# A hybrid attention and expert kernel: the band writes of local attention move from SyncE's to ScalarE's DMA queue, and the order of the program is planned anew

## The chip, the cores and the metric

The kernel runs on one core of a Trainium2 chip. The metric is the device time of one execution in microseconds (us). Three runs of the kernel before took 1734.58, 1738.28 and 1737.67 us, median 1737.67 us.

The engines are named as in the profile: PE (TensorE, matmuls and transposes), PEld (its weight loads), DVE (VectorE), ACT (ScalarE), POOL (GpSimd), SP (SyncE). Each runs its own list of instructions in order and waits for the others by semaphores. In the kernel before all transfers are started by SP.

## The reference

Eight sequences of 512 rows by 256 columns go through four residual blocks. Cut to what matters:

```
x = x + local_attention(layernorm(x))     # 16 heads of 16; each row looks 0..40, 96, 128 and 384 rows back
x = x + experts(layernorm(x))             # sigmoid, router, 8 small experts, 2 kept by weight, sigmoid, layernorm
x = x + causal_attention(layernorm(x))    # 16 heads of 16, all earlier rows
x = x + experts(layernorm(x))             # the same weights again

# local attention, with the offsets 0..40, 128, 96, 384
idx = t - offset
scores = einsum('bhtd,bhtjd->bhtj', q, k[idx] * (1 + scale_embed)) / 4 + pos_bias      # idx < 0 masked
attn = softmax(scores)
out = einsum('bhtj,bhtjd->bhtd', attn, v[idx]) * if_gain                               # then @ w_out
```

## The kernel before, in words

One call treats one sequence in one block. A0 to A7 are the calls of local attention, B0 to B7 those of causal attention, F0 to F15 those of the experts. Attention runs in the order A0, A1, B0, A2, B1, A3, ... B5, A7, B6, B7, and F0 to F15 follow in the same order, each one call behind, so that at any time an attention call, the next one and an expert call are interleaved. F with an even number from 2 to 12 stands beside the end of a local call, F with an odd number beside a causal call. "Phases" are the steps of a call.

Local attention (A). The layer norm is taken (DVE, with a power on POOL), transposed (phase turn, PE, L1551) and projected (qk, v). DVE multiplies queries with shifted keys in 24 sets (prod, L1306), PE adds the products up per head (L1625, L1632) and ACT copies the sums out (sT). Then for each of four tiles of 128 rows: PE turns the scores (tS, L1600), DVE takes the maxima off (L1262, L1265), ACT takes the exponential in place (p, L1091). The first 41 of 44 columns of that tile, the near ones, go to a band buffer in DRAM (write, 128 pieces of 2624 bytes, 328 KB) and come back as a wider block in which each row is shifted by its number (read, 1344 KB, L909). PE turns the band (pA, L1645, and pB, L1654), multiplies with the values (oT, L1665, L1670), turns back (on, L1576), DVE divides and adds the far columns' part that POOL made (L1273 to L1279), and PE turns again and projects (oNT, L1586; pr, L1543 with oNT).

The read of tile i waits for the landing of the write of tile i, and from the third tile on for PE's last pA and pB of the tile before the last. The read of the first tile is planned behind the second tile's exponential.

Causal attention (B). The projections are split into three bfloat16 parts, stacked through DRAM, and raw scores are formed head by head (S, L1697) for the row maxima (DVE, L1361). The maxima are turned (mT, L1683) and sent through DRAM. Then for each of four groups of four heads, eleven fills of turned scores (ST, L1709 and L1713) are turned into weights by ACT's exponential (L1135), and four steps of PV (L1732) add up the output, which ACT copies out (oT, L1141). on, oNT and pr follow as above, with L1381, L1386 and L1388 on DVE.

Experts (F). turn (L1551 on arena_F), four projections (enc, L1543 on arena_F), cont, router (rh, lg), 16 hidden tiles (hid, L1543 on cont_hi and cont_lo, relu on ACT at L1168), gates turned and spread (gT, gb), four expert outputs (eo, L1806; DVE weights and adds them at L1446 and L1451), c2s (L1543 on arena_F, tanh on ACT at L1185), two halves of dec (L1821), tanh (L1190), a second layer norm and the closing sum (L1468, L1473).

What sets the order. Nothing is scheduled by hand. Functions such as `local_phases` list each phase with its engine, an assumed duration and what it needs. `ordered()` plays these lists through once at build time: it always takes the block that can start first by the assumed durations, and between blocks that start in the same tick (`TICK`) the one with the larger urgency, which is `PULL` of its kind, plus `CALL_PULL` of its call, minus `DEPTH` times the length of the chain behind it. From that come one list per engine and the PSUM banks. The emitted programs follow the lists; waits are by semaphore, so that a wrong duration makes a worse order and nothing else. A change of any assumed duration, or of `TICK`, `DEPTH`, `PULL` or `CALL_PULL`, can therefore move instructions of all engines in the whole program.

The numbers of the lines of the kernel after differ from these: from SP's program on they are 6 to 8 lower, and 1 higher behind ACT's new function.

Of the kernel before, what the change touches and what calls it, by code (L numbers as in the profile page):

```python
# [7 lines left out]
P = 128  # L8
NB, T, D = 8, 512, 256
TT = T // P  # L10
KD = D // P
H, HD = 16, 16
# [5 lines left out]
NEAR = 41  # L18
# [130 lines left out]
def local_phases():  # L149

    p = Phases()
# [12 lines left out]
    for q, of in enumerate(SETS):  # L164
        hf, g, _, r = PRODUCTS[of[0]]
# [10 lines left out]
    for kind, i in TILES:  # L176
# [4 lines left out]
        elif kind == "p":  # L181
            p.put(("p", i), ("ACT", 0.68, ("tS", i, "DVE")))
            p.put(("write", i), ("SP", 0.4, ("p", i, "ACT")), ("DMA", 2.6))
            if i > 0:
                for k in (0, 1) if i == 1 else (i,):
                    p.put(("read", k), ("SP", 0.4, ("write", k, "DMA"),
                                        *([("pA", k - 2, 3, "PE")] if k >= 2 else []),
                                        *([("pB", k - 2, 1, "PE")] if k >= 3 else [])), ("DMA", 7.0))
            p.put(("far", i), ("POOL", (0.62, 2.12, 2.12, 3.63)[i], ("p", i, "ACT"), ("shift", "DMA"),
# [141 lines left out]
def calls():  # L331
# [18 lines left out]
LOAD, CLOCK = 0.1, 1.0  # L350
TICK, DEPTH = 0.02, 1.55

PULL = {
    ("A", "DVE"): {"prod": 3430, "on": 470, "pB": 170},
    ("A", "PE"): {"tS": 780, "on": 990, "oNT": 350},
    ("B", "ACT"): {"mT": -1390, "ST": -2340},
    ("B", "DVE"): {"qk": 280, "S": -80, "on": -680},
    ("B", "PE"): {"turn": 1070, "qk": 2960, "S": 4290, "mT": 130, "ST": 1930, "oNT": 1020, "pr": 170},
    ("F", "ACT"): {"gexp": -20},
    ("F", "DVE"): {"stats": 1490, "xn": -150, "cont": -1470, "lg": -300, "gates": -810},  # L360
    ("F", "PE"): {"turn": -620, "hid": 316, "eo": 1710, "dec": 10230},
}
CALL_PULL = {
# [3 lines left out]
    "setup": [0],  # L367
# [250 lines left out]
PARITY = ("_even", "_odd")  # L618
# [25 lines left out]
def build(nc, x_dram, kept_dram, setup_dram, out_dram):  # L644
    fp32, bf16, fp32r = mybir.dt.float32, mybir.dt.bfloat16, mybir.dt.float32r
    ACT = mybir.ActivationFunctionType
# [7 lines left out]
    with ctx:  # L654
# [88 lines left out]
        cont = part(T, "F", at=0)  # L743
# [57 lines left out]
        def nth(u, name, k):  # L801

            return sem[u.stage][name], u.nth * SIGNALS[u.stage][name] + k
# [68 lines left out]
        def _(sp):  # L872
# [18 lines left out]

            def write_band(u, k):

                sp.wait_ge(*SETTLED)
                sp.wait_ge(*nth(u, "pa_ready", k + 1))
                dst = band_dram[k, :].rearrange("(t r) -> t r", t=P)[:, 0:NEAR * H]
                sp.dma_start(dst, p_nat[:, k % 2, 0:NEAR, :].rearrange("p j h -> p (j h)")
                             ).then_inc(sem["A"]["band_written" + PARITY[k % 2]], 16)

            def read_band(u, k):  # L900
# [11 lines left out]
            def local_attention(u, name):  # L912
                if name == "shift":
# [13 lines left out]
                    sp.wait_ge(setup_band, TT * 16)  # L927
                elif name[0] == "write":
                    write_band(u, name[1])
                else:  # L930
                    read_band(u, name[1])
# [120 lines left out]
        def _(act):  # L1052
# [4 lines left out]
            def read_xnT(u, norm, k):  # L1057
                act.wait_ge(*bank_full(u, ("xnT", k)))
                ps, read = place(u, ("xnT", k))
                nc.scalar.copy(norm.xnT[:, k, :], ps[:]).then_inc(read, 1)  # L1060

            def read_oNT(u, i):
# [3 lines left out]
                               ).then_inc(read, 1)  # L1066

            def local_attention(u, name):
                kind, i = name[0:2]
                if kind == "turn":  # L1070
                    read_xnT(u, norms["AB"], i)
                elif kind == "qk":
                    act.wait_ge(*bank_full(u, name))
# [836 lines left out]
```

## Time and profile before

| | |
|---|---|
| timed runs, median (lowest to highest) | 1737.67 us (1734.58 to 1738.28) |
| profiled execution: own time, span of its trace | 1734.03 us, 1731.9 us |
| PE busy | 1580.9 us, 91% |
| DVE busy | 1282.0 us, 74% |
| ACT busy | 787.8 us, 45% |
| DMA queue of SP, share of the 16 engines' time | 23.3% |

The profile is of one execution. An engine counts as busy while it computes; instructions that only wait or start a transfer do not count. A timeline row has the start, the duration, the engine, the line of the kernel, what is written from what, and the number of instructions merged into the row; brackets at its end hold the idle time just before it and what ended that. An engine's waits are listed with the one that ended them, so the last of several causes is seen.

### The profile page before, as it was taken

The page shows a single profiled execution, that of the slowest core. Times are in us where ns is not written, and L with a number is a line of the kernel's source. Part 1 is how long each engine was busy: PE and PEld are TensorE (multiplying, and loading weights), DVE is VectorE, ACT ScalarE, POOL GpSimd, SP SyncE. Part 2 cuts the span into 40 slices and gives each one's busy share as a digit, 9 for nine tenths or more (in the row PEclk, how much of TensorE's full clock was granted, in tenths as well). Part 3 has the DMA queues.
Part 4 walks back from the last instruction along what each step waited for, and adds up shares of the span by engine and source line. Part 5 has one row for each costly group of instructions (what it writes and reads, how often), then busy time and mean ns, then how long its engine had stood idle before and what let it go on. Part 6 is the DMA issues. An engine that isn't in the chain of part 4 may idle for free. (4 is left out here: it accounts for less than half of the span.)

```text
span 1731.9 us, 28223 instructions
## 1 busy us (share of the span) xinstructions
PE 1580.9 (91%) x10560; PEld 882.0 (51%) x10560; DVE 1282.0 (74%) x3138; ACT 787.8 (45%) x1474; POOL 141.6 (8%) x155
## 2 busy tenths in 40 slices
PE   6599899999999999999999999999989998997976
PEld 2164465546555465554654556454655546454533
DVE  7969757896569966798767976699666996746633
ACT  1134346445364544644355353644536444552633
POOL 1010110101101020000101011010200001000000
PEclk9899999999999999999999999999999999998989
DMA  9230440014301161022500244001520216013000
GB/s 318 79 121 1 159 148 2 16 73 172 86 3 39 50 219 40 2 87 86 172 2 15 75 141 117 2 16 74 184 75 3 74 50 207 5 39 111 3 13 13
DMA packets 50261, 133.96 MB, mean 77 GB/s; under 512 B 6256, under 2 KB 22576, under 8 KB 45520
## 3 DMA queue, kind: packets, MB, share of 16 engines
q1 hardware_dynamic: 50128, 132.16, 23.3%
q8 instruction: 87, 1.43, 0.3%
q14 instruction: 46, 0.38, 0.1%
HBM read 80.99 MB, written 46.04 MB: 73 GB/s over the span
## 5 line engine op out<-in xcount | busy, mean ns | idle before, releaser
L1306 DVE TENSOR_TENSOR arena_AB<-qT,kT 128x2048 f32<-128x2048 f32 (+3 forms) x240 | 400.1, 1719 | 11.9 <-PE bank L1625 5.5
L1361 DVE CUSTOM_DVE_ANT_0 bank<-bank,causal_b 128x512 f32<-128x512 f32 (+3 forms) x512 | 234.1, 525 | 105.4 <-PE bank L1697 104.9
L1543 PE MATMUL bank<-arena_F,kept 128*128 128x512 f32 x512 | 235.6, 609 | 7.2 <-DVE arena_F L1451 4.8
L1625 PE MATMUL bank<-arena_AB,slot_w 128*32 128x512 f32 x1408 | 198.1, 612 | 32.6 <-DVE arena_AB L1306 31.4
L1135 ACT ACTIVATE arena_AB<-bank 128x512 f32<-128x512 f32 (+1 forms) x352 | 167.0, 585 | 70.2 <-PE bank L1713 69.8
L1168 ACT ACTIVATE arena_F<-bank,kept 128x512 f32<-128x512 f32 x256 | 159.0, 688 | 20.0 <-PE bank L1543 17.7
L1543 PEld LDWEIGHTS bank<-arena_F,kept 128*128 128x128 f32 x512 | 96.5, 195 | 124.7 <-issue 113.1
L1543 PE MATMUL bank<-cont_hi,by_cont 128*128 128x512 f32 (+1 forms) x272 | 115.9, 426 | 9.6 <-DVE arena_AB L1361 6.5
L1821 PE MATMUL bank<-kept,arena_F 128*128 128x256 f32 x512 | 117.0, 382 | 7.1 <-ACT arena_F L1185 6.6
L1543 PE MATMUL bank<-xnT,kept 128*128 128x512 f32 x256 | 120.0, 622 | 2.2 <-ACT xnT L1060 1.5
L1806 PE MATMUL bank<-arena_F,kept 128*64 128x512 f32 x512 | 120.5, 602 | 0.4 <-ACT arena_F L1181 0.2
L1001 POOL TENSOR_TENSOR rstd_F<-var_eps_F,minus_half 128x4 f32<-128x4 f32 x32 | 40.2, 1256 | 973.8 <-DVE var_eps_F L1236 973.8
L1821 PEld LDWEIGHTS bank<-kept,arena_F 128*128 128x128 f32 x512 | 95.2, 190 | 26.5 <-ACT arena_F L1185 10.4
L1459 DVE TENSOR_TENSOR arena_F<-bank,kept 128x512 f32<-128x512 f32 x32 | 22.1, 691 | 116.8 <-PE bank L1821 116.8
L1543 PE MATMUL bank<-cont_lo,by_cont 128*128 128x512 f32 (+1 forms) x272 | 107.1, 394 | 0.0
L1709 PE MATMUL bank<-arena_AB 99*128 99x256 bf16 (+3 forms) x512 | 103.8, 301 | 0.2
L1625 PEld LDWEIGHTS bank<-arena_AB,slot_w 128*32 128x32 f32 x1408 | 35.2, 109 | 133.6 <-DVE arena_AB L1306 69.6
L1732 PE MATMUL bank<-arena_AB,V_b 128*32 128x512 f32 (+3 forms) x1024 | 87.1, 441 | 10.4 <-ACT arena_AB L1135 8.8
L1697 PE MATMUL bank<-arena_AB 96*128 96x512 bf16 (+3 forms) x512 | 89.3, 310 | 7.4 <-DMA arena_AB<-ones_b 4.1
L1713 PE MATMUL bank<-causal_T,ident_b 128*128 128x128 bf16 (+2 forms) x352 | 86.0, 244 | 0.0
L1543 PEld LDWEIGHTS bank<-xnT,kept 128*128 128x128 f32 x256 | 50.7, 202 | 60.6 <-issue 56.5
L1152 ACT ACTIVATE arena_F<-bank,half_enc_b 128x512 f32<-128x512 f32 x64 | 44.0, 687 | 79.9 <-PE bank L1543 79.9
(186 smaller groups left out, 2359.9 us busy)
## 6 DMA issues: line engine op xcount, KB each, us to landing
arena_AB<-band SPq DMA_DIRECT2D x32, 1344.0 KB, 6.6
arena_AB<-stacks SPq DMA_DIRECT2D x64, 384.0 KB
stacks<-arena_AB SPq DMA_DIRECT2D x48, 256.0 KB, 2.6
band<-arena_AB SPq DMA_DIRECT2D x32, 328.0 KB, 3.9
stacks<-xnT SPq DMA_DIRECT2D x32, 256.0 KB, 2.6
band<-kT SPq DMA_DIRECT2D x4, 1352.0 KB, 23.1
stacks<-xn SPq DMA_DIRECT2D x16, 256.0 KB, 3.0
kept<-kept_pack SPq DMA_DIRECT2D x1, 3765.0 KB, 18.8
```

Of the source, the lines that this page charges most:

```text
L1135: nc.scalar.activation(p_T[:, n % RS, cols[0]:cols[-1] + 1, 0:w], ps[:, 0:len(cols) * w].rearrange("p (c q) -> p c q", c=len(cols)), ACT.E ...
L1168: nc.scalar.activation(hid[:, n % RH, :], ps[:], ACT.Relu, bias=c("be1", n, 1)).then_inc(read, 1)
L1306: ins = nc.vector.tensor_tensor(prod[SET_AT[i]][:, col:col + c, :], qT[:, hf, :].unsqueeze(1).broadcast_to([P, c, T]), k, ALU.mult)
L1361: ins = nc.vector.tensor_tensor_reduce(out=s, in0=s, in1=causal[:, (TT - 1 - i) * P:T], scale=-1.0, scalar=BIG, op0=ALU.add, op1=ALU.min, ...
L1543: ins = nc.tensor.matmul(out(ps), w, x, start=n == 0, stop=n == len(pairs) - 1)
L1625: ins = nc.tensor.matmul(ps[HS * col:HS * (col + 1), :], slot_w[:, slot(n), :], prod[SET_AT[i]][:, col, :], start=r == 0, stop=False, skip ...
L1697: ins = nc.tensor.matmul(ps[:, at:at + (i + 1) * P], stacks[0:K, h // 4, 0, h % 4, i * P:(i + 1) * P], stacks[0:K, h // 4, 1, h % 4, 0:(i ...
L1709: nc.tensor.matmul(ps[:, at * w:(at + 1) * w], stacks[0:K + 3, g, 1, col, k * P:(k + 1) * P], stacks[0:K + 3, g, 0, col, k * P:T], start=a ...
L1713: ins = nc.tensor.matmul(ps[:, 0:number * w].rearrange("p (c q) -> p c q", c=number)[:, :, 0:P], ident_b[:], causal_T[:].unsqueeze(1).broa ...
L1732: ins = nc.tensor.matmul(ps_o[HS * col:HS * (col + 1), k * P:T], V_b[:, k, columns_of(4 * g + col)], p_T[:, n % RS, col, 0:w], start=k == ...
L1806: ins = nc.tensor.matmul(ps[M * e:M * (e + 1), :], we2[:, 2 * n + e, k, :], hid[:, (4 * n + 2 * e + k) % RH, :], start=k == 0, stop=k == 1)
L1821: ins = nc.tensor.matmul(ps[:, i * D:(i + 1) * D], t_moe[:, k, at:at + P], dec_w[:, k, :], start=k == 0, stop=k == KF - 1)
```

## The change

The function that starts a band write is taken out of SP's program and put into ACT's. ACT waits for its own exponential's semaphore and then starts the transfer on its own queue. In `local_phases` the phase write now belongs to ACT with 0.6 us in place of SP with 0.4 us; the assumed landings of the writes change from 2.6 us to 2.4 or 3.2 us by tile, those of the reads from 7.0 us to 6.6, 8.3, 6.0 and 6.5 us. `TICK`, `DEPTH` and all of `PULL` and `CALL_PULL` have new values.

```diff
-            p.put(("write", i), ("SP", 0.4, ("p", i, "ACT")), ("DMA", 2.6))
+            p.put(("write", i), ("ACT", 0.6, ("p", i, "ACT")), ("DMA", (2.4, 2.4, 3.2, 3.2)[i]))
...
-                                        *([("pB", k - 2, 1, "PE")] if k >= 3 else [])), ("DMA", 7.0))
+                                        *([("pB", k - 2, 1, "PE")] if k >= 3 else [])), ("DMA", (6.6, 8.3, 6.0, 6.5)[k]))
...
-TICK, DEPTH = 0.02, 1.55
+TICK, DEPTH = 0.04, 0.62
...
-    ("A", "PE"): {"tS": 780, "on": 990, "oNT": 350},
+    ("A", "ACT"): {"write": 620, "oNT": -720},
...
-            def write_band(u, k):
-
-                sp.wait_ge(*SETTLED)
-                sp.wait_ge(*nth(u, "pa_ready", k + 1))
-                dst = band_dram[k, :].rearrange("(t r) -> t r", t=P)[:, 0:NEAR * H]
-                sp.dma_start(dst, p_nat[:, k % 2, 0:NEAR, :].rearrange("p j h -> p (j h)")
-                             ).then_inc(sem["A"]["band_written" + PARITY[k % 2]], 16)
...
-                elif name[0] == "write":
-                    write_band(u, name[1])
...
+            def write_band(u, i):
+                act.wait_ge(setup_band, TT * 16)
+                act.wait_ge(*nth(u, "pa_ready", i + 1))
+                dst = band_dram[i, :].rearrange("(t r) -> t r", t=P)[:, 0:NEAR * H]
+                nc.scalar.dma_start(dst, p_nat[:, i % 2, 0:NEAR, :].rearrange("p j h -> p (j h)")
+                                    ).then_inc(sem["A"]["band_written" + PARITY[i % 2]], 16)
...
+                elif kind == "write":
+                    write_band(u, i)
```

The first place is ACT's list at the end of local call A4, beside expert call F6. L1091 (L1092 after) is the exponential of a tile, L1185 (L1186) the tanh of c2s, L1097 (L1098) the copy of a turned band, the DMA row the band write. Before:

```order
L1091 ACTIVATE arena_AB<-arena_AB 128x704
L1168 ACTIVATE arena_F<-bank,kept 128x512
L1091 ACTIVATE arena_AB<-arena_AB 128x704
L1185 ACTIVATE arena_F<-bank,half_c2s_b 128x512
L1091 ACTIVATE arena_AB<-arena_AB 128x704
L1185 ACTIVATE arena_F<-bank,half_c2s_b 128x512 x3
L1091 ACTIVATE arena_AB<-arena_AB 128x704
L1097 COPY arena_AB<-bank 128x512 x4
```

And after:

```order
L1092 ACTIVATE arena_AB<-arena_AB 128x704
L1064 DMA band<-arena_AB 128x656
L1092 ACTIVATE arena_AB<-arena_AB 128x704
L1064 DMA band<-arena_AB 128x656
L1186 ACTIVATE arena_F<-bank,half_c2s_b 128x512 x2
L1092 ACTIVATE arena_AB<-arena_AB 128x704
L1186 ACTIVATE arena_F<-bank,half_c2s_b 128x512 x2
L1064 DMA band<-arena_AB 128x656
L1092 ACTIVATE arena_AB<-arena_AB 128x704
L1064 DMA band<-arena_AB 128x656
L1098 COPY arena_AB<-bank 128x512 x4
```

Two writes stand ahead of the first c2s tanh, the third behind two such tanh, the fourth behind the last exponential.

The second place is PE's list a little earlier in the same calls, with the PSUM banks' numbers: L1543 on cont_lo (L1544 after) is the end of a hidden tile, L1806 (L1807) the expert outputs, L1600 (L1601) the turned scores of the tiles, four rows to a tile, and L1543 on arena_F (L1544) the first c2s. Before:

```order
L1543 MATMUL bank1<-cont_lo,by_cont 128x512
L1806 MATMUL bank5<-arena_F,kept 64x512 x4
L1806 MATMUL bank6<-arena_F,kept 64x512 x4
L1600 MATMUL bank0<-kept,arena_AB 128x128 x2
L1600 MATMUL bank0<-kept,arena_AB 128x96
L1600 MATMUL bank7<-kept,arena_AB 128x128 x2
L1600 MATMUL bank7<-kept,arena_AB 128x96
L1600 MATMUL bank4<-kept,arena_AB 128x128 x2
L1600 MATMUL bank4<-kept,arena_AB 128x96
L1600 MATMUL bank1<-kept,arena_AB 128x128 x2
L1600 MATMUL bank1<-kept,arena_AB 128x96
L1543 MATMUL bank2<-arena_F,kept 128x512
```

And after:

```order
L1601 MATMUL bank3<-kept,arena_AB 128x128 x2
L1601 MATMUL bank3<-kept,arena_AB 128x96
L1601 MATMUL bank1<-kept,arena_AB 128x128 x2
L1601 MATMUL bank1<-kept,arena_AB 128x96
L1807 MATMUL bank5<-arena_F,kept 64x512 x4
L1807 MATMUL bank7<-arena_F,kept 64x512 x4
L1601 MATMUL bank4<-kept,arena_AB 128x128 x2
L1601 MATMUL bank4<-kept,arena_AB 128x96
L1601 MATMUL bank6<-kept,arena_AB 128x128 x2
L1601 MATMUL bank6<-kept,arena_AB 128x96
L1544 MATMUL bank0<-arena_F,kept 128x512
```

Before, two of the four tiles are turned ahead of three hidden tiles and the expert outputs, and two behind; after, all hidden tiles come first, three tiles are turned ahead of the expert outputs and one behind. Calls F4, F6, F8, F10 and F12 are moved in this way; F2 stood so already.

The third place is PE's list from the end of B6 to the start of F14. L1576 (L1577) is on, L1586 (L1587) oNT, L1543 on oNT (L1544) pr, L1543 on xnT and L1564 (L1544, L1565) the projections of B7, L1551 on arena_F (L1552) the turn of F14. Before:

```order
L1564 MATMUL bank<-kept,xnT 128x256 x8
L1576 MATMUL bank<-kept,arena_AB 128x128 x8
L1586 MATMUL bank<-kept,oN 128x128 x2
L1576 MATMUL bank<-kept,arena_AB 128x128 x4
L1543 MATMUL bank<-kept,oNT 128x256 x2
L1586 MATMUL bank<-kept,oN 128x128 x4
L1576 MATMUL bank<-kept,arena_AB 128x128 x4
L1543 MATMUL bank<-kept,oNT 128x256 x4
L1586 MATMUL bank<-kept,oN 128x128 x2
L1543 MATMUL bank<-kept,oNT 128x256 x2
L1551 MATMUL bank<-kept,arena_F 128x128 x8
```

And after:

```order
L1544 MATMUL bank<-xnT,kept 128x512 x2
L1577 MATMUL bank<-kept,arena_AB 128x128 x8
L1544 MATMUL bank<-xnT,kept 128x512 x6
L1565 MATMUL bank<-kept,xnT 128x256 x8
L1587 MATMUL bank<-kept,oN 128x128 x4
L1577 MATMUL bank<-kept,arena_AB 128x128 x8
L1544 MATMUL bank<-kept,oNT 128x256 x4
L1587 MATMUL bank<-kept,oN 128x128 x4
L1544 MATMUL bank<-kept,oNT 128x256 x4
L1552 MATMUL bank<-kept,arena_F 128x128 x8
```

After, three of the four projections of B7 and its values stand between on and oNT of B6. In both lists nothing stands between B6's last pr and the turn of F14.

## Rows read from the trace of the kernel before

**Rows 1.** The page: busy time, share of the span and instructions by engine.

```profile
PE 1580.9 (91%) x10560; PEld 882.0 (51%) x10560; DVE 1282.0 (74%) x3138; ACT 787.8 (45%) x1474; POOL 141.6 (8%) x155
```

**Rows 2.** Windows, from F8's turn to F10's, F10's to F12's.

```profile
970.40:1176.80 206.40, 196.99 (x1325) 109.77 (x1324) 160.92 (x393) 97.89 (x184) 19.05 (x18) 0.98 0.23 73
1176.80:1378.50 201.70, 192.07 (x1313) 108.11 (x1312) 155.50 (x385) 97.89 (x184) 17.04 (x18) 1.00 0.23 75
```

**Rows 3.** Timeline of SP's queue, end of A4: the first two reads.

```profile
812.87 3.43 SPq L909 DMA_DIRECT2D arena_AB<-band  x2
```

**Rows 4.** The line of the band writes: duration of an issue, landing.

```profile
L897 SPq DMA_DIRECT2D band<-arena_AB x32: 319/320/363, 78.2 to 1432.1; - x32
...
DMA to landing us min/median/max: 2.2/3.9/8.4
```

**Rows 5.** Timeline of ACT, end of A4 beside F6.

```profile
815.96 0.69 ACT L1185 ACTIVATE arena_F<-bank,half_c2s_b 128x512 f32<-128x512 f32 x1 [3.74 <-PE bank L1543]
...
823.78 1.07 ACT L1097 COPY arena_AB<-bank 128x512 f32<-128x512 f32 x2 [3.76 <-PE bank L1645]
```

**Rows 6.** Timeline of all engines, first tile of A1: exponential, write, read, pA.

```profile
193.06 0.79 ACT L1091 ACTIVATE arena_AB<-arena_AB 128x704 f32<-128x704 f32 x1 [1.32 <-DVE arena_AB L1265]
...
193.94 2.30 SPq L897 DMA_DIRECT2D band<-arena_AB  x2
...
196.33 2.40 SPq L909 DMA_DIRECT2D arena_AB<-band  x2
...
202.56 0.66 PE L1645 MATMUL bank<-kept,arena_AB 128*128 128x128 f32 x2 [5.74 <-issue]
```

**Rows 7.** Timeline of PE, F6 and A4: last gb, c2s, first pA.

```profile
805.56 0.38 PE L1543 MATMUL bank<-gT,pair_sel 128*128 128x512 bf16 x1
...
814.80 3.70 PE L1543 MATMUL bank<-arena_F,kept 128*128 128x512 f32 x8 [0.25 <-DVE arena_F L1451]
...
823.14 1.97 PE L1645 MATMUL bank<-kept,arena_AB 128*128 128x128 f32 x16
```

**Rows 8.** Timeline of PE, F2 and A2: the same three.

```profile
395.25 0.38 PE L1543 MATMUL bank<-gT,pair_sel 128*128 128x512 bf16 x1
...
405.56 3.70 PE L1543 MATMUL bank<-arena_F,kept 128*128 128x512 f32 x8 [1.35 <-DVE arena_F L1451]
...
413.90 0.27 PE L1645 MATMUL bank<-kept,arena_AB 128*128 128x128 f32 x1
```

**Rows 9.** Waits of PE, 459 to 1470 us: total, times, longest.

```profile
PE bank L1625 <- DVE arena_AB L1306: 8.3, 18, 0.8
...
PE bank L1732 <- ACT arena_AB L1135: 5.2, 11, 0.6
```

**Rows 10.** Waits of PE, 200 to 459 us.

```profile
PE bank L1625 <- DVE arena_AB L1306: 2.3, 2, 2.1
...
PE bank L1543 <- ACT xnT L1060: 0.8, 1, 0.8
```

**Rows 11.** Timeline of PE, B6's outputs and F14's turn.

```profile
1561.06 0.44 PE L1586 MATMUL bank<-kept,oN 128*128 128x128 f32 x2 [3.01 <-DVE oN L1381]
...
1574.71 1.97 PE L1551 MATMUL bank<-kept,arena_F 128*128 128x128 f32 x8 [5.61 <-DVE arena_F L1248]
```

**Rows 12.** Chain that ended last, B7's exponentials: start, duration, instructions merged.

```profile
1642.46 2.60 ACT arena_AB L1135 x6
```

**Rows 13.** Windows, B7's last two groups of heads.

```profile
1640.00:1657.00 17.00, 13.77 (x137) 6.07 (x137) 5.98 (x19) 12.40 (x27) 1.01 (x1) 1.00 0.10 32
```

**Rows 14.** Timeline of all engines: B1's last pr, F4's xn, F4's turn.

```profile
549.67 1.97 PE L1543 MATMUL bank<-kept,oNT 128*128 128x256 f32 x8
551.48 7.03 PE L1543 MATMUL bank<-xnT,kept 128*128 128x512 f32 x16
...
558.64 1.37 DVE L1248 TENSOR_SCALAR arena_F<-x_second,mv_F,rstd_F 128x256 f32<-128x256 f32 x4
...
561.80 0.38 PE L1551 MATMUL bank<-kept,arena_F 128*128 128x128 f32 x2
```

More of the change, by code:

```diff
@@ L350 @@
 LOAD, CLOCK = 0.1, 1.0
-TICK, DEPTH = 0.02, 1.55
+TICK, DEPTH = 0.04, 0.62
 PULL = {
-    ("A", "DVE"): {"prod": 3430, "on": 470, "pB": 170},
-    ("A", "PE"): {"tS": 780, "on": 990, "oNT": 350},
[L356 to L361, printed above, removed]
+    ("A", "ACT"): {"write": 620, "oNT": -720},
[5 rows of a table added]
+    ("F", "ACT"): {"hid": 950},
+    ("F", "DVE"): {"xn": -760, "cont": -2950, "lg": -570, "gates": -80, "eo": -780},
+    ("F", "PE"): {"turn": -1360, "hid": 420, "eo": 190, "dec": 10220},
+    ("setup", "DVE"): {"scaled": 1030},
 }
 CALL_PULL = {
[3 rows of a table removed]
[3 rows of a table added]
     "setup": [0],
```

11 rows, old and new, of tables (CALL_PULL, PULL) are left out of this document.

## The prediction

> **What bounds the kernel now.** I read the table of engines first, then windows over whole periods, then the waits of PE, and last the timelines at the places where the order is moved. The table [rows 1] shows PE busy for 1580.9 of 1731.9 us; DVE follows with 74%, ACT with 45%. Two periods in the middle (an attention call of each kind, two expert calls) take 206.40 and 201.70 us with PE busy for 196.99 and 192.07 [rows 2], so some 10 us of each period are PE's idle time, in pieces of 0.3 to 6 us. PE's own work is not touched by the change. What it can move is that idle time, and what the order lets stand beside it.
>
> The path of the band shows itself best where nothing covers it, in the first tile of A1 [rows 6]: the exponential ends at 193.06 + 0.79 = 193.85, SP begins the write at 193.94, the read begins at 196.33, the first pA runs at 202.56, and PE has then been idle for 5.74 us. So write to read takes 2.4 us, read to pA 6.2 us, and between exponential and write there are 0.09 us: SP is not late. In the other local calls the band is covered. In A4 the reads begin at 812.87 [rows 3], so at 6.2 us the first has landed at 819.1, while PE comes to its first pA at 823.14 after c2s and dec of F6 [rows 7]; 4.0 us are to spare. That end of a local call is set by the expert call beside it.
>
> **The writes on ACT: 0 us.** There are 32, and one issue takes SP 0.32 us, at most 0.363 [rows 4]. No row of before shows ACT starting a transfer. ACT has idle time where they fall: 3.74 us before the first tanh of c2s and 3.76 us before the copies of pA [rows 5], and by the new list two writes stand in each stretch (the third behind two tanh, so that one waits behind some 1.4 us of tanh at 0.69). Queued behind a write on ACT are the next exponential, the tanh of c2s (dec waits for it) and the copies of pA (oT waits for them); two issues of 0.32 us against 3.7 us of idle time delay none of them. If no cover held, 32 x 0.363 = 11.6 us would be added. On the other side, 0.09 us cannot shrink to much: at the uncovered A1, and at A0, a write that began at once would give 0.2 us in all; a read no longer queued behind the second write on one queue could give more, at most the 328 of 1344 KB that the write is of the read's traffic, 328 / 1344 x 6.2 = 1.5 us. I take 0, nearest to the rows of A4, with ends -1.6 and +11.6.
>
> The rows of A1 show a write and then a read on one queue, 2.4 us apart. The Trainium skill, page "DMA: Bandwidth & Descriptors", section "Issuing engines are not separate DMA queues", says that transfers begun by several engines run on the same 16 DMA engines all the same, and that spreading the starts saves only the sequencer's time of starting them; by that rule the sum stays as it is. The same page's "Queues, rings and completion order" has each DMA engine alternate between the queues it has work for, packet by packet, where one queue would be served in order; by that rule the read of A1 would share time with the write of tile 1 rather than stand behind it, and the sum would be 1.5 us lower at most. No run so far shows a second queue.
>
> **The even expert calls: +5.4 us.** In F4, F6, F8, F10 and F12 the hidden tiles now all come ahead of the turned scores; F2 stood so already, and thereby shows the price. From the last spread of gates (gb) to the first pA, F6 took 823.14 - 805.56 = 17.58 us [rows 7] and F2 413.90 - 395.25 = 18.65 us [rows 8], the same work but for one tile turn. In F2 c2s waited 1.35 us for DVE's sum of the experts, in F6 0.25: with fewer turned scores behind eo, PE reaches c2s before DVE is done. 5 x 1.07 = 5.4 us. Ends: 0 if DVE, with its own order moved too, comes as early as in F6, and 5 x 1.35 = 6.8 us if the whole of F2's wait is added.
>
> **The odd halves (causal calls): -3 us.** Their order is planned anew everywhere, and what the fills of ST, PV and the product sums of the next local call wait for is the pool from which a gain can come: from F3's turn to F13's, 8.3 us in 18 waits for products and 5.2 us in 11 waits for weights [rows 9], 13.5 in all. The new order has a more regular pattern, but it interleaves the same chains of ACT and DVE, so I take about a quarter of it. Ends: -13.5 if all of it goes; +4.7, the difference that two periods of the one order show already (206.40 against 201.70), if the new pattern is the worse one.
>
> **Three single places: -2.3 us.** At A1 and B0 the second oT of A1 now stands where PE waited 0.8 us for xnT, and the wait of 2.1 us for products [rows 10] has other work ahead of it; I take the first in full and half of the second, -1.8, ends -2.9 and 0. Between B6 and B7 three projections and the values of B7 now stand where PE waited 3.01 us for DVE's oN [rows 11]; but DVE has to make the splits of those projections ahead of the outputs, and the turn of F14, for which PE waits 5.61 us, has nothing new ahead of it. Half of the 3.01: -1.5, ends -3.0 and +1.8 (one projection, 7.03 / 4 = 1.76 [rows 14], which then is no cover later). At the end, behind the last dec of F14, 29 exponential fills remain in place of 22. A fill takes ACT 2.60 / 6 = 0.43 us [rows 12], so 7 x 0.43 = 3.0 us more of a chain in which ACT is busy for 12.40 us of 17.00 and PE for 13.77 [rows 13]. Since both are nearly the bound there, I take a third, +1.0, ends 0 and +3.0.
>
> **The sum.** 0 + 5.4 - 3 - 1.8 - 1.5 + 1.0 = +0.1 us. The profiled execution took 1734.03 us, which would become 1734.1. The three runs have their median at 1737.67, 3.6 us higher, so I forecast 1738 us. About 0.2% (3.5 us) is what a measurement of this kernel can tell from no change.
>
> **Rivals.** *Faster.* The pattern of the odd halves frees PE of all the waits of rows 9. For it: 18 and 11 short waits of at most 0.8 us are what a slight change of order mends, and the new list has two sums of PV or products between fills of ST nearly throughout. Against: DVE is busy for 160.92 of 206.40 us [rows 2] and has little room to be earlier. It gives -13.5 in place of -3, so 1723.6 for the profiled execution, 1727 for the median.
>
> *Slower: the turn of the even expert call comes late.* The turn of F4 needs all of DVE's second norm, which begins when B1's last pr is done. Behind this pr stand four projections and the values of A4 as cover: it ended at 549.67 + 1.97 = 551.64, the turn ran at 561.80, 10.16 us of other work [rows 14]. DVE's chain ended at 558.64 + 1.37 = 560.01, 8.37 us after the pr. In the new list one projection (1.76 us) is moved ahead of that pr, so the cover is 10.16 - 1.76 = 8.4 us. The point from which it decides is a chain longer than 8.4 us, which is 0.03 us from what it was: any DVE work taken in ahead of the norm makes PE wait. With a set of products in DVE's way the wait could be as long as the projection that was moved, 5 x 1.76 = 8.8 us in F4 to F12: 1743 for the profiled execution, 1746 for the median. For it: there is no margin in that sum. Against: the projection ahead of pr gives DVE as much time to do other work earlier.
>
> *Slower by ACT's issues.* Two issues cover 3.74 us from 1.87 us each. At 3 us each, 2 x 1.13 us would be added at c2s in each of six calls (A2 to A7), 13.6 us in all. For it: no row shows ACT's price; against it: SP's 0.32 us for the same transfer.
>
> *The change doesn't do what it says.* "Right behind the exponential" holds for the tiles 0 and 1, and in the list of A4 not for tile 2, whose write stands behind the third and fourth tanh of c2s, at no cost, as PE's pA is not that far. Its time is the forecast's.
>
> **Chances and range.** The forecast, within 0.2%: 37%. The faster rival and smaller gains of its kind: 33%. Slower: 30%, of it the late turn 22%, ACT's issues 3%, and 5% for the upper ends of the even calls and the tail. The ends of the terms add up to -21.5 and +29.3, which don't come together; to leave out some 20%, I take the faster rival with a few us more of gain, 1722, and the late turn with the even calls' upper end and half of the odd halves' loss, 1754.
>
> **What would show it.** Right, if PE still waits about 5.7 us before A1's first pA; if c2s of F4 to F12 waits 1.1 to 1.4 us for DVE; if ACT's idle time before c2s and pA shrinks by about 0.6 us with nothing behind it later; if the wait of 3.01 us for oN is halved. Wrong, and faster, if the product and weight waits between F3 and F13 fall from 13.5 to near 0; wrong, and slower, if the turns of F4 to F12 wait for DVE's norm by more than 0.5 us each, or if a write's issue on ACT is seen above 1 us. A change of the reads' landings (6.2 us at A1) by more than 1 us would speak against the first term.

## The result, and the profile after

| | before | after |
|---|---|---|
| timed runs, median (lowest to highest) | 1737.74 us (1734.58 to 1740.11, 7 runs) | 1744.53 us (1741.77 to 1745.90, 7 runs) |
| ratio, 95% interval | | 1.004 (1.003 to 1.005) |
| profiled execution: own time, span | 1734.03, 1731.9 us | 1745.90, 1743.8 us |

The change makes the kernel 6.8 us slower, where no change was forecast. The two profiled executions stand further apart, 11.9 us, because that of before lies 3.7 us below its median and that of after 1.4 above; so the traces tell where, and the medians how much. They differ in the clock, too: the mean granted clock of the whole span was 0.977 before and 0.970 after (1 is PE's 2.4 GHz level; pieces of the span ran at 1.2 GHz).

PE works as long as before and waits longer. The table of engines of the kernel after (compare [rows 1]):

```profile
PE 1581.5 (91%) x10539; PEld 885.2 (51%) x10560; DVE 1284.6 (74%) x3138; ACT 786.4 (45%) x1474; POOL 146.1 (8%) x155
```

Most of it is lost in five stretches, each from the turn of an odd expert call (F3, F5, F7, F9, F11) to the first dec of the even call behind it. Both ends stand behind the same work of PE in both orders (for F9 the start is the first row behind turn and values, which change places), the weight loads agree in number to within one (861 in both rows below, in the count behind the second busy time), and the clock is at its full 2.4 GHz level in each of them. The windows over these five stretches, first row and sum (length, then busy time by engine, and the granted clock as the first number behind POOL's), before:

```profile
459.66:614.71 155.05, 149.85 (x863) 76.37 (x861) 125.79 (x277) 80.82 (x150) 8.47 (x7) 1.00 0.12 42
...
sum 775.69, PE 747.59 PEld 378.69 DVE 630.22 ACT 402.83 POOL 46.42; mean PE 149.52 PEld 75.74 DVE 126.04 ACT 80.57 POOL 9.28
```

and after:

```profile
459.88:616.92 157.04, 148.94 (x860) 76.34 (x861) 126.18 (x277) 80.33 (x150) 10.17 (x7) 1.00 0.12 43
...
sum 782.86, PE 742.59 PEld 379.20 DVE 630.50 ACT 400.41 POOL 50.84; mean PE 148.52 PEld 75.84 DVE 126.10 ACT 80.08 POOL 10.17
```

That is 782.86 - 775.69 = 7.2 us, about what the medians show. This sum is the finest measure here: in a kernel whose stretches are those of before it comes out again as 775.67 us (e12 below). What PE waits for between F3's turn and F13's shows two places (total, times, longest). Before, beside [rows 9]:

```profile
PE bank L1543 <- DVE arena_F L1451: 1.5, 5, 0.5
```

and after:

```profile
PE bank L1626 <- DVE arena_AB L1307: 15.6, 20, 1.4
PE bank L1544 <- DVE arena_F L1452: 7.3, 5, 1.5
...
PE bank L1733 <- ACT arena_AB L1136: 0.8, 2, 0.5
```

PV's waits for weights nearly went (5.2 to 0.8 us), but products are waited for 15.6 us in place of 8.3, and c2s waits 7.3 us for DVE's sum of the experts in place of 1.5. PE comes to the products earlier, but DVE does not to the same degree. PE's sums of the sixth set behind F3's turn, before and after:

```profile
540.90 1.06 PE L1625 MATMUL bank<-arena_AB,slot_w 128*32 128x512 f32 x8 [0.40 <-DVE arena_AB L1306]
...
536.22 1.06 PE L1626 MATMUL bank<-arena_AB,slot_w 128*32 128x512 f32 x8 [1.37 <-DVE arena_AB L1307]
```

They begin 536.22 - 459.88 = 76.34 us behind that turn in place of 540.90 - 459.66 = 81.24, and PE has waited for DVE longer. The wait at c2s is the end of the even call. PE's timeline of F6 and A4 after [rows 7]:

```profile
807.51 0.38 PE L1544 MATMUL bank<-gT,pair_sel 128*128 128x512 bf16 x1
817.83 3.70 PE L1544 MATMUL bank<-arena_F,kept 128*128 128x512 f32 x8 [1.45 <-DVE arena_F L1452]
822.47 3.71 PE L1822 MATMUL bank<-kept,arena_F 128*128 128x256 f32 x16 [0.94 <-ACT arena_F L1186]
826.01 1.97 PE L1646 MATMUL bank<-kept,arena_AB 128*128 128x128 f32 x16
```

From gb to pA: 826.01 - 807.51 = 18.50 us, where it was 17.58. ACT in the same place (compare [rows 5]). The third write stands behind the fourth tanh in ACT's list, and its start is seen 0.06 us ahead of that tanh, while the third tanh still runs:

```profile
820.43 0.78 ACT L1092 ACTIVATE arena_AB<-arena_AB 128x704 f32<-128x704 f32 x1
821.11 0.68 ACT L1186 ACTIVATE arena_F<-bank,half_c2s_b 128x512 f32<-128x512 f32 x1
821.62 0.33 ACTq L1064 DMA_DIRECT2D band<-arena_AB  x1
821.68 0.69 ACT L1186 ACTIVATE arena_F<-bank,half_c2s_b 128x512 f32<-128x512 f32 x1
```

The first tile of A1, uncovered as before [rows 6]:

```profile
192.46 0.79 ACT L1092 ACTIVATE arena_AB<-arena_AB 128x704 f32<-128x704 f32 x1 [1.32 <-DVE arena_AB L1266]
193.34 0.33 ACTq L1064 DMA_DIRECT2D band<-arena_AB  x1
...
195.60 2.57 SPq L903 DMA_DIRECT2D arena_AB<-band  x2
...
201.80 2.58 PE L1646 MATMUL bank<-kept,arena_AB 128*128 128x128 f32 x11 [5.57 <-issue]
```

The write begins 0.09 us behind the exponential's end, as from SP; read to pA takes 6.20 us (6.23 before). An issue takes ACT 0.326 us, and the writes land sooner here, median 2.6 us against 3.9 [rows 4] (the last section says why that is not put down to the queue):

```profile
L1064 ACTq DMA_DIRECT2D band<-arena_AB x32: 326/326/341, 78.4 to 1441.4; - x32
...
DMA to landing us min/median/max: 2.2/2.6/6.6
```

B6's outputs and F14's turn [rows 11]: oN is no longer waited for, the turn a little longer.

```profile
1567.81 0.60 PE L1587 MATMUL bank<-kept,oN 128*128 128x128 f32 x4
...
1580.59 1.97 PE L1552 MATMUL bank<-kept,arena_F 128*128 128x128 f32 x8 [6.90 <-DVE arena_F L1249]
```

### The profile page after: what moved, and what is told of

The parts are those of the page before. It is cut to its first block and busy times, and to the rows that moved or that the text cites. A ratio compares the mean times of both kernels' runs of the same rounds, so it can differ in the third digit from the quotient of the medians.

```text
span 1743.8 us, 28218 instructions
## 1 busy us (share of the span) xinstructions
PE 1581.5 (91%) x10539; PEld 885.2 (51%) x10560; DVE 1284.6 (74%) x3138; ACT 786.4 (45%) x1474; POOL 146.1 (8%) x155
## 5 line engine op out<-in xcount | busy, mean ns | idle before, releaser
L1544 PE MATMUL bank<-arena_F,kept 128*128 128x512 f32 x512 | 237.5, 613 | 14.1 <-DVE arena_F L1452 10.9
L1169 ACT ACTIVATE arena_F<-bank,kept 128x512 f32<-128x512 f32 x256 | 159.4, 696 | 17.8 <-PE bank L1544 15.5
L1544 PEld LDWEIGHTS bank<-arena_F,kept 128*128 128x128 f32 x512 | 97.4, 196 | 126.3 <-issue 106.0
L993 POOL TENSOR_TENSOR rstd_F<-var_eps_F,minus_half 128x4 f32<-128x4 f32 x32 | 46.2, 1442 | 988.2 <-DVE var_eps_F L1237 988.2
L1544 PE MATMUL bank<-cont_hi,by_cont 128*128 128x512 f32 (+1 forms) x272 | 114.7, 422 | 9.7 <-DVE arena_AB L1362 6.7
L1544 PE MATMUL bank<-xnT,kept 128*128 128x512 f32 x256 | 122.0, 626 | 1.4 <-issue 0.7
L1807 PE MATMUL bank<-arena_F,kept 128*64 128x512 f32 x512 | 120.2, 601 | 1.1 <-ACT arena_F L1169 0.9
L1544 PE MATMUL bank<-cont_lo,by_cont 128*128 128x512 f32 (+1 forms) x272 | 106.8, 393 | 0.0
L1544 PEld LDWEIGHTS bank<-xnT,kept 128*128 128x128 f32 x256 | 50.5, 204 | 59.0 <-issue 55.6
```

Source lines behind the costliest of these rows:

```text
L1169: nc.scalar.activation(hid[:, n % RH, :], ps[:], ACT.Relu, bias=c("be1", n, 1)).then_inc(read, 1)
L1544: ins = nc.tensor.matmul(out(ps), w, x, start=n == 0, stop=n == len(pairs) - 1)
L1807: ins = nc.tensor.matmul(ps[M * e:M * (e + 1), :], we2[:, 2 * n + e, k, :], hid[:, (4 * n + 2 * e + k) % RH, :], start=k == 0, stop=k == 1)
```

## The experiments

The first theory was that the queue costs nothing and the order everything. To take them apart, the kernels below hold the planner with both sets of tables. `ordered(OLD, "SP")` gives the lists of before and `ordered(NEW)` those of after; `spliced()` cuts both where they have done the same phases on an engine, and takes each piece from the one or the other as `take_old` says. Where lists are mixed, the PSUM banks are dealt anew; in e8 and e12 this leaves the sum within 1 us of before, and what part the banks have in e2, e3 and e9 was not taken apart. The measured medians stand beside those of before from the same chip: 1736.9 us for e1 to e4, 1737.5 for e5 to e8, 1736.3 for e9 to e12. "The sum" is that of the five stretches above, 775.69 us before.

**e1: the queue alone.**

```diff
+    was["SP"] = [x for x in was["SP"] if x not in writes]
+    for u, name in writes:
+        was["ACT"].insert(was["ACT"].index((u, ("p", name[1]))) + 1, (u, name))
...
-ORDER, FILLS = ordered()
+ORDER, FILLS = spliced(), ordered(OLD, "SP")[1]
```

> The order and the PSUM banks of the kernel before on every engine; the only edit is that ACT, and no longer SP, starts each band write, right behind its exponential. Theory (the forecast's first term, the queue itself costs nothing): 1737.7 us as before, within 3.5 us; the first pA of A1 still waits about 5.7 us. Rival (ACT's issues or a second queue are what made the changed kernel slower): 1744.5 us, with ACT's copies or tanh late behind the writes. Rival (the read of A1 no longer queues behind the second write): 1736 us, with the wait at A1 shorter by up to 1.5 us.

Measured: 1743.72 us, ratio 1.0041 (1.0029 to 1.0053). The theory falls: in the order of before, the move of 32 writes by itself costs the whole 6.8 us. The sum is 782.19 us, 6.5 more, all of it between gT and dec of the even calls (1.30 to 1.35 us in each); F2 adds 0.57. ACT's timeline at the end of A4, before:

```profile
816.83 0.79 ACT L1091 ACTIVATE arena_AB<-arena_AB 128x704 f32<-128x704 f32 x1 [0.18 <-DVE arena_AB L1265]
817.52 1.83 ACT L1185 ACTIVATE arena_F<-bank,half_c2s_b 128x512 f32<-128x512 f32 x3
```

and in e1:

```profile
820.17 0.79 ACT L1158 ACTIVATE arena_AB<-arena_AB 128x704 f32<-128x704 f32 x1 [0.18 <-DVE arena_AB L1332]
821.04 0.33 ACTq L1130 DMA_DIRECT2D band<-arena_AB  x1
821.42 1.84 ACT L1252 ACTIVATE arena_F<-bank,half_c2s_b 128x512 f32<-128x512 f32 x3 [0.46 <-ACT arena_AB L1158]
```

Before, the tanh begins 0.10 us ahead of the exponential's end. With the write between them ACT lets the exponential end, starts the write, and the tanh begins 0.46 us behind that end: 0.56 us later for a write of 0.33. PE meets this twice in a call, at the second expert output (behind the relu that stands behind write 0) and at dec:

```profile
814.45 1.94 PE L1873 MATMUL bank<-arena_F,kept 128*64 128x512 f32 x8 [0.49 <-issue]
816.32 1.44 PE L1667 MATMUL bank<-kept,arena_AB 128*128 128x128 f32 x12
818.14 3.70 PE L1610 MATMUL bank<-arena_F,kept 128*128 128x512 f32 x8 [0.38 <-DVE arena_F L1518]
823.51 3.71 PE L1888 MATMUL bank<-kept,arena_F 128*128 128x256 f32 x16 [1.67 <-ACT arena_F L1252]
```

0.49 at the output (none before), 1.67 at dec (1.10 before), and the rest at c2s. For the 0.49 the profile names no engine, but ACT's last relu ended at 814.35, 0.10 us before the output began, and it had itself waited 0.52 us behind the exponential and write 0.

**e6: the same, with writes 0 and 2 behind the relu or tanh that follow.**

```diff
+for u, name in [x for x in ORDER["ACT"] if x[1][0] == "write" and x[1][1] in (0, 2)]:
+    at = ORDER["ACT"].index((u, name))
+    ORDER["ACT"].remove((u, name))
+    while ORDER["ACT"][at][1][0] in ("hid", "c2s"):
+        at += 1
+    ORDER["ACT"].insert(at, (u, name))
```

> The order of before with the band writes on ACT, but the writes of tiles 0 and 2 stand behind the relu or tanh that follow their exponential, and no longer ahead of them; those of tiles 1 and 3 stay right behind theirs. Theory (what costs time in the queue-only kernel is that relu and tanh stand behind a write in ACT's list, 0.5 us at eo, 0.57 us at dec in a call): from gb to pA 17.4 to 17.7 us again, 1737 us. Rival (a second DMA queue, or the issue on ACT wherever it stands, costs the 6.8 us): 1743.7 us.

Measured: 1738.49 us, ratio 1.0004 (0.9996 to 1.0012), sum 775.46 us. So neither the second queue nor the issue by itself costs anything; what costs is work that PE needs behind the write in ACT's list. ACT in e6, where the write of tile 2 stands behind all three tanh in the list:

```profile
817.62 1.25 ACT L1268 ACTIVATE arena_F<-bank,half_c2s_b 128x512 f32<-128x512 f32 x2
818.70 0.33 ACTq L1146 DMA_DIRECT2D band<-arena_AB  x1
818.76 0.69 ACT L1268 ACTIVATE arena_F<-bank,half_c2s_b 128x512 f32<-128x512 f32 x1
```

The exponential that the write waits for has long ended, the issue runs beside the second tanh, and the last tanh begins 0.06 us behind the issue's start. The kernel after has its third write in the same manner, and the two tanh around its start begin 821.68 - 821.11 = 0.57 us apart.

**e7: the wait without the write.** SP starts the writes; ACT only waits for its exponential.

```diff
             def write_band(u, i):
-                act.wait_ge(setup_band, TT * 16)
                 act.wait_ge(*nth(u, "pa_ready", i + 1))
-                nc.scalar.dma_start(dst, ...)
```

> The kernel before, with the writes on SP as before; the only edit is that ACT waits for the end of each of its own 32 band exponentials, where the queue-only kernel has the write, and starts nothing. Theory (a write on ACT costs 0.57 us, 0.33 us of it the issue, the rest that ACT has to let its exponential end): 0.24 / 0.57 of the 7.2 us of the queue-only kernel, 3 us, 1740 us. Rival (the issue alone costs): 1737 us. Rival (the wait is all, and the issue hides in it): 1744 us.

Measured: 1741.20 us, ratio 1.002 (1.0009 to 1.0031). The theory's 3 us lie in the interval; the sum, 777.40 us, has 1.7, of which 0.85 are in F12's stretch alone. The tanh begins 0.03 us behind the exponential's end, 0.13 later than before, so of the 0.56 us a good fifth is the wait and the rest the issue with what surrounds it:

```profile
817.83 0.79 ACT L1165 ACTIVATE arena_AB<-arena_AB 128x704 f32<-128x704 f32 x1
818.65 1.84 ACT L1259 ACTIVATE arena_F<-bank,half_c2s_b 128x512 f32<-128x512 f32 x3
```

**e5: the changed order, writes back on SP.**

```diff
+ORDER, FILLS, WHEN = ordered(NEW)
+for u, name in [x for x in ORDER["ACT"] if x[1][0] == "write"]:
+    ORDER["ACT"].remove((u, name))
...
+    ORDER["SP"].insert(at, (u, name))
```

> The changed kernel's order and PSUM banks on PE, DVE, ACT and POOL; the only edit is that SP starts the band writes again. Theory (the changed order already keeps the writes out of the way of PE, and pays for it with the wait of 1.45 us at c2s, which hangs on DVE and the order): 1744 us, as the changed kernel, from gb to pA still 18.5 us in F4 to F12. Rival (writes on ACT cost their 7 us in any order): 1737.5 us.

Measured: 1743.38 us, ratio 1.0037 (1.0024 to 1.0049); sum 782.84 us against 782.86. In the changed order the queue costs nothing. So queue and order are two prices for the same thing, not two terms to add: the old order pays for writes on ACT, and the new one, which keeps them out of the way, pays whichever engine starts them.

**e2: even ends as before, e4: everything behind F12's dec as before**, both in the changed kernel.

```diff
+    return any(a <= t < b for a, b in (*((gt[n], dec[n] + 20.0) for n in (4, 6, 8, 10, 12)),))    # e2
+    return any(a <= t < b for a, b in ((dec[12] + 20.0, 9999.0),))                                # e4
```

> The changed kernel with one stretch of F4, F6, F8, F10 and F12 in the order of before on PE, DVE and ACT: from the turn of the gates (gT) to the last turned tile (tS) ahead of c2s, that is two tiles turned ahead of three hidden tiles and the expert outputs, and two behind. PSUM banks are dealt anew. Theory (the even ends cost what F2 showed): from the last gb to the first pA 18.5 us go back to 17.4 to 17.6 in five calls, 5.1 us in all, 1744.5 - 5.1 = 1739.4 us. Rival (what PE waits for at c2s is won or lost again before the next turn, since DVE sets that time): no change, 1744.5 us within 2 us.

> The changed kernel with everything behind the dec of F12 in the order of before on PE, DVE and ACT (B6, B7, F13 to F15). PSUM banks are dealt anew. Theory (the traces: behind dec of F12 the changed kernel loses another 2.8 us): 1741.7 us, with the wait of 3 us for oN back and the wait at F14's turn shorter. Rival (the forecast's terms for B6 to B7 and the tail, -1.5 and +1.0 us): 1745 us.

e2: 1748.14 us, ratio 1.0065 (1.0052 to 1.0077), not faster but slower than the changed kernel. With e1 the reason for the missing gain is plain: the old ends bring back the writes ahead of relu and tanh (dec waits 1.47 to 1.67 us again), 18.74 to 19.01 us from gb to pA in F4 to F12. That explains 1.5 us; the sum is 783.44 us, 0.6 more, and what makes up the rest of the 3.6 us stays open. The profiled execution can't show it: it is the fastest of the five, 1744.83 us at a granted clock of 0.976, and the other four took 1747.7 to 1749.0 us at 0.971 to 0.973. e4: 1743.82 us, 1.0042 (1.0029 to 1.0055), the same as the changed kernel within the intervals.

**e3: odd halves as before in the changed kernel, e8: new odd halves in the kernel before, e9: new even ends in the kernel before.** In e8 and e9 SP starts the writes.

```diff
+    return any(a <= t < b for a, b in (*((dec[n - 1] + 20.0, gt[n + 1]) for n in (3, 5, 7, 9, 11)),))         # e3
+    return not any(a <= t < b for a, b in (*((dec[n - 1] + 20.0, gt[n + 1]) for n in (3, 5, 7, 9, 11)),))     # e8
+    return not any(a <= t < b for a, b in (*((gt[n], dec[n] + 20.0) for n in (4, 6, 8, 10, 12)),))            # e9
```

> The changed kernel with the odd halves in the order of before on PE, DVE and ACT: from behind the dec of F2, F4, F6, F8 and F10 to the turned gates of the even call that follows the odd one (F4 to F12). PSUM banks are dealt anew. Theory (the traces: from the odd call's turn to the even call's turn the changed kernel is 8.5 us longer in the five odd halves, of which some 5 us are products that stand ahead of the even call's turn only after the change): the odd halves lost 3 to 4 us, so 1744.5 - 3.5 = 1741 us, and the waits for products fall from 15.6 to about 8 us while those for weights rise from 0.8 to 5. Rival (the forecast's third term, the new odd halves gain 3 us): 1747.5 us.

> The kernel before with the writes on SP and its order, but in the odd halves (from behind the dec of F2, F4, F6, F8 and F10 to the turned gates of F4 to F12) the order of the changed kernel on PE, DVE and ACT. PSUM banks are dealt anew. Theory (the changed kernel with the old odd halves took 4.4 us longer, so the new ones gain that): 1736.9 - 4.4 = 1732.5 us. Rival (the profiles of before and after, in which the new odd halves are 3 to 4 us longer, were right and the 4.4 us came from the banks dealt anew): 1740.5 us.

> The kernel before with the writes on SP and its order, but with the changed kernel's order at the ends of F4, F6, F8, F10 and F12 on PE, DVE and ACT (from the turned gates to the last turned tile). PSUM banks are dealt anew. Theory (the forecast's second term, and the 18.5 us from gb to pA that the changed kernel also has with its writes on SP): + 5.1 us, 1742.6 us. Rival (the order of the ends costs nothing by itself, and the changed kernel is slower by its odd halves): 1737.5 us.

e3: 1748.90 us, 1.0069 (1.0056 to 1.0083); e8: 1739.26, 1.0006 (0.9997 to 1.0015); e9: 1746.67, 1.0053 (1.0038 to 1.0067). e8 is the clean one, since it has no new ends and no writes on ACT. Its sum:

```profile
sum 776.64, PE 742.20 PEld 378.85 DVE 629.37 ACT 400.53 POOL 52.29; mean PE 148.44 PEld 75.77 DVE 125.87 ACT 80.11 POOL 10.46
```

and its wait for products from 459 to 1472 us:

```profile
PE bank L1709 <- DVE arena_AB L1390: 15.5, 20, 1.4
```

The new odd halves cost 776.64 - 775.69 = 0.95 us, as timed (-0.5 to +2.6), and gain neither 3 nor 4.4. (The 8.5 us in the expectation of e3 were read between turns that do not stand behind the same work.) The 15.5 us of waits for products are theirs, not the queue's. e3 and e9 show that the halves don't add up: in e9 the sum is 786.39 us, 10.7 more than before, though from gb to pA it has the 18.48 to 18.67 us that were expected (5.4 us in five calls). The other 5 us are lost ahead of gb, where PE waits for product sets 21 and 22 (12.6 us of waits for products in all, 8.3 before); the old odd halves leave one product more to be done behind the even call's turn than the new ends count on. In F6 of e9 (none of the two waits is in e8):

```profile
801.83 1.06 PE L1709 MATMUL bank<-arena_AB,slot_w 128*32 128x512 f32 x6 [0.25 <-DVE arena_AB L1390]
...
805.22 1.06 PE L1709 MATMUL bank<-arena_AB,slot_w 128*32 128x512 f32 x6 [0.46 <-DVE arena_AB L1390]
```

e3 has the same seam (sum 786.17, 3.3 more than the changed kernel). So of the 7.2 us of the changed kernel, 0.95 are the odd halves', and the new ends add 782.84 - 776.64 = 6.2 to them.

**e10 and e11: what in the new ends costs time.** Two edits of PE's list alone, in the kernel before.

```diff
+    pe.remove((a, ("tS", 2)))                             # e10: tile 2 ahead of the expert outputs
+    pe.insert(pe.index((u, ("eo", 2))), (a, ("tS", 2)))
...
+    for i in (0, 1):
+        pe.remove((a, ("tS", i)))
+    at = pe.index((u, ("eo", 2)))                         # e11: tiles 0 and 1 behind all hidden tiles
+    pe[at:at] = [(a, ("tS", 0)), (a, ("tS", 1))]
```

> The kernel before, writes on SP; the only edit is that PE turns tile 2 ahead of the expert outputs of F4, F6, F8, F10 and F12 and no longer behind them, so that one tile stands between them and c2s in place of two. Theory (c2s waits for DVE's sum of the experts, which begins with the expert outputs): outputs and sum come one tile turn later, 0.6 us in each call, so from gb to pA 18.0 to 18.2 us, 3 us in all, 1740.5 us. Rival (DVE is held up by the maxima of tiles 0 and 1 alone, which stay early here): 1737.5 us.

> The kernel before, writes on SP; the only edit is that PE turns tiles 0 and 1 behind all hidden tiles of F4, F6, F8, F10 and F12 and no longer ahead of three of them; two tiles still stand behind the expert outputs. Theory (DVE takes the maxima of tiles 0 and 1 off ahead of its sum of the experts in its list, so the sum comes as much later as these tiles are turned, three hidden tiles or 1.4 us): from gb to pA 18.7 to 19.0 us, 6.8 us in all, 1744.3 us. Rival (only the cover behind the expert outputs counts, which is as before): 1737.5 us.

e10: 1742.08 us, 1.0030 (1.0020 to 1.0041); e11: 1742.85 us, 1.0034 (1.0022 to 1.0047). Both theories hold in size by the sums, 779.38 (+3.7) and 781.95 (+6.3), and from gb to pA, 18.07 to 18.58 and 18.74 to 18.91 us. The timed runs of e10 have more than its theory's 3 us, 5.8 (3.5 to 7.1), and where the rest lies was not found. In e10 c2s waits:

```profile
818.66 3.70 PE L1627 MATMUL bank<-arena_F,kept 128*128 128x512 f32 x8 [0.99 <-DVE arena_F L1535]
```

In e11 the reason given was wrong, though. PE's waits stand at the expert outputs, for ACT:

```profile
813.95 1.94 PE L1892 MATMUL bank<-arena_F,kept 128*64 128x512 f32 x8 [1.11 <-ACT arena_F L1254]
817.66 3.70 PE L1629 MATMUL bank<-arena_F,kept 128*128 128x512 f32 x8 [0.40 <-DVE arena_F L1537]
```

The exponential of tile 0 stands ahead of the last relu in ACT's list; when the tile is turned late, relu waits behind an exponential that waits for DVE:

```profile
812.33 0.79 ACT L1177 ACTIVATE arena_AB<-arena_AB 128x704 f32<-128x704 f32 x1 [1.42 <-DVE arena_AB L1351]
813.03 0.67 ACT L1254 ACTIVATE arena_F<-bank,kept 128x512 f32<-128x512 f32 x1
```

The changed kernel has all relus ahead of the exponentials, and so meets the same lateness at DVE's sum instead (1.45 us at c2s).

**e12: the new end alone**, in the kernel before, writes on SP.

```diff
+    return not any(a <= t < b for a, b in ((dec[12] + 20.0, 9999.0),))
```

> The kernel before with the writes on SP and its order up to the dec of F12, and the changed kernel's order behind it (B6, B7, F13 to F15) on PE, DVE and ACT. PSUM banks are dealt anew. Theory (the stretches of the traces: F13's turn to F14's is 3.4 us shorter, dec of F14 to F15's turn 6.6 us longer, 2.7 us lost in all): 1740.2 us. Rival (the forecast's terms, -1.5 us for B6 to B7 and +1.0 us for the tail): 1737 us.

Measured: 1736.79 us, ratio 1.0001 (0.9992 to 1.0011): no change, as the forecast's terms had it. From F12's dec to the end of the span the two first profiles stand 2.7 us apart (1743.8 - 1440.59 against 1731.9 - 1431.38), and the timed runs don't bear that out. The granted clock there was 0.95 in the profile before and 0.93 in that after, which may account for the 2.7 us (0.02 of 303 us of PE's time is 6 us, an estimate):

```profile
1431.38:1731.90 300.52, 254.07 (x1606) 148.97 (x1606) 163.65 (x558) 136.13 (x264) 13.61 (x16) 0.95 0.17 53
...
1440.59:1743.80 303.21, 256.24 (x1602) 149.35 (x1606) 163.43 (x558) 135.85 (x264) 13.61 (x16) 0.93 0.17 52
```

No experiment beats the kernel before; e6, e8 and e12 equal it within their intervals.

## Why the prediction was right or wrong

The time lies in the stated range, but the likeliest case, no change, was not what came, and neither rival on the slow side is what came in its place. That the time lies in the range is luck in so far as its upper part was made for the late turn, which did not come.

- **Writes on ACT, 0 us: right for the changed order** (e5), and by the argument given: two writes in idle time of 3.7 us, nothing behind them late. It left out that this holds by the order alone. Where relu or tanh stand right behind a write, the 32 writes cost 6.8 us in all (e1), by 0.56 us at such a place and not by the 0.32 of an issue. The trace of before showed part of the reason, a tanh that begins 0.10 us ahead of the exponential's end, and it was not read. The rival of ACT's issues had the place, but wanted 1.87 us each; the issue took 0.33.
- **A second queue:** read to pA at A1 took 6.20 us against 6.23. The gain of at most 1.5 us that was put beside the Trainium skill, "DMA: Bandwidth & Descriptors", "Queues, rings and completion order", is not seen at this one uncovered read. The same page's "Issuing engines are not separate DMA queues", by which a second issuing engine saves only the sequencer's time, agrees with these two numbers.
- **Even ends, +5.4 us: right.** F4 to F12 took 1.11, 0.92, 1.07, 1.01 and 1.03 us longer from gb to pA, 5.1 in all, with c2s waiting 1.45 us. But the price is not a property of that stretch alone (6.2 us with the new odd halves, 10.7 with the old).
- **Odd halves, -3 us: the step that failed.** They cost 0.95 us (e8). "About a quarter of it" took the pool as one: the 5.2 us for weights did go, but PE then came to the products earlier, and DVE, whose products set the time there, was earlier by less: the sixth set behind F3's turn came 4.9 us sooner, and PE waited for it 1.37 us in place of 0.40. The waits only changed their name, from 13.5 to 16.4 us. That DVE "has little room" was said against the rival and not applied to the term. The upper end of this term, +4.7, was a wrong reading as well: the two periods of [rows 2] have the same idle time (206.40 - 196.99 = 9.41 and 201.70 - 192.07 = 9.63 us), and the longer one differs by PE's own work, with 12 more matmuls and at a granted clock of 0.98 in place of 1.00.
- **A1 and B0, -1.8 us: wrong.** The wait for xnT is gone, but PE now waits 1.15 us for ACT's copy of a turned band (at 206.60 us); the wait for products is still there (2.0 us at the longest, 2.1 before), and from F1's turn to F2's PE takes 106.76 us against 106.12.
- **B6 to B7, -1.5 us: right in kind,** 3.0 us at oN gone, 1.3 more at F14's turn. **Tail, +1.0:** together with it no change in the timed runs (e12).
- **The rival of the late turn** did not come: none of the turns of F4 to F12 waits for the norm.

With the odd halves at +0.95 and A1 at 0 the sum would have been 5.4 + 0.95 + 0 - 1.5 + 1.0 = +5.9 us, where 6.8 (5.2 to 8.7) were measured. (The ends of the terms as they are listed add up to -21.0 and +27.9 us, not to -21.5 and +29.3; the range does not hang on that.)

## What to carry to other kernels

In this kernel a DMA started by ACT cost what stood behind it in ACT's list: placed right behind the instruction that makes its data, it waited for that instruction's end and delayed the next one, which cost time where another engine waited for that next one; placed behind the relu or tanh that PE waits for, it cost nothing that shows. When an order is planned anew, a wait that goes is a gain only if the engine that is waited for next comes earlier by as much. And orders are compared in stretches with the same work at both ends, since the pieces of two orders don't add up.

## What the runs showed of the hardware that was not expected

ACT overlaps instructions: the tanh begins about 0.10 us ahead of the end of the exponential before it. With a wait for that exponential between them it began 0.13 us later (e7), with a DMA start behind such a wait 0.56 us later (e1); a DMA start whose data were ready, behind another ACT instruction, cost nothing that shows (e6).

In the changed order the writes landed in a median of 2.6 us from ACT's queue, against 3.9 from SP's before. How much of this is the queue's doing is not shown. With SP starting the writes in the changed order the median was 3.2 us (e5), and with ACT starting them in the order of before 3.5 (e1); but among the kernels whose writes SP starts it goes from 2.8 (e9) to 3.9 with the order and the execution. The reads' median went from 6.6 to 6.1 us; it was 6.6 in e1 and 6.5 in e5. No kernel was faster for it.
